# Which states' products GpSimd makes in pass 0 of a selective scan: states 3, 7, 10, 14 or states 4, 9, 14

### Which function is being tuned?

```python
delta = softplus(x @ wd1.T @ wd2.T + wd2_b)      # 512 channels e
A = -exp(A_log)                                  # 512 x 16 states n
Bm, Cm = x @ wB.T, x @ wC.T
def step(h, inp):
    d_l, b_l, c_l, x_l = inp
    h = exp(d_l[:, :, None] * A) * h + (d_l * x_l)[:, :, None] * b_l[:, None, :]
    y_l = einsum('ben,bn->be', h, c_l)
    return (h, y_l)
...
y = ys + x * W_D
y = y * silu(skip)
return resid + y @ out_w.T
```

### What was edited?

Before, the units whose product GpSimd makes were chosen for each pass: states 3, 7, 10 and 14 in pass 0, and 4, 9 and 14 in pass 1. After, they are 4, 9 and 14 in both. Lists that follow from it (`pool_units`, `BEFORE`, the DMA of B's rows, the spreads of B by TensorE, the semaphore counts) follow the same rule. GpSimd makes 6 products in a chunk in place of 7, VectorE 26 in place of 25.

```diff
-    ON_POOL, AHEAD = ((3, 7, 10, 14), (4, 9, 14)), 3
+    ON_POOL, AHEAD = (4, 9, 14), 3
...
-        pool_units = [M for M in range(ALL_UNITS) if M % N in ON_POOL[M % UNITS // N]]
+        pool_units = [M for M in range(ALL_UNITS) if M % N in ON_POOL]
...
-                if n in ON_POOL[p]:
+                if n in ON_POOL:
                     i = BEFORE[M]
                     need(sp, pool_mult, i - B_RING + 1)
...
                 if j == 0:
-                    if n in ON_POOL[p]:
+                    if n in ON_POOL:
                         dve.wait_ge(pool_mult, BEFORE[M] + 1)
                     else:
                         dve.wait_ge(mult_done, M - BEFORE[M] + 1)
```

### What does the profiler show before the change?

How to read it: one execution, slowest core, us unless ns; L and a number is a source line. 1 busy time by engine, 2 the same in 40 slices (tenths; PEclk the granted TensorE clock), 3 DMA queues, 4 the chain that set the end, 5 groups by cost and what they waited for, 6 DMA issues and landing times. The chain is left out here.

```text
span 1961.8 us, 27108 instructions
## 1 busy us (share of the span) xinstructions
PE 1775.7 (91%) x9647; PEld 1395.8 (71%) x9647; DVE 1436.1 (73%) x2211; ACT 1062.6 (54%) x1854; POOL 1067.3 (54%) x637
## 2 busy tenths in 40 slices
PE   6888889898989889677999999999998799999999
PEld 2556566656656566556788888888776588888888
DVE  4899999999999999997766666663443455555555
ACT  5876767778786767676344443342333333343433
POOL 3889899999999898998511111111444411111111
PEclk9998999999999999879999999999999899999999
DMA  6223233332323233250000000000000000000000
GB/s 190 86 82 107 88 102 93 99 96 95 96 87 108 88 100 94 84 195 29 1 1 1 0 0 1 4 18 6 1 0 0 1 12 11 11 11 11 4 15 15
DMA packets 58515, 100.06 MB, mean 51 GB/s; under 512 B 11056, under 2 KB 11184, under 8 KB 58288
## 3 DMA queue, kind: packets, MB, share of 16 engines
q1 hardware_dynamic: 58416, 98.83, 16.0%
HBM read 94.09 MB, written 4.72 MB: 50 GB/s over the span
## 5 line engine op out<-in xcount | busy, mean ns | idle before, releaser
L380 POOL TENSOR_TENSOR m_U<-m_U,m_C 128x1024 f32<-128x1024 f32 x256 | 602.9, 2365 | 43.4 <-DVE m_U L878 33.2
L517 PEld LDWEIGHTS m_y<-ident,m_U 128*128 128x128 f32 x2048 | 252.8, 148 | 118.4 <-issue 72.4
L878 DVE TENSOR_TENSOR_SCAN m_U<-m_dA,m_carry,m_U 128x512 f32<-128x512 f32 x256 | 311.1, 1263 | 6.9 <-ACT m_dA L749 6.3
L517 PE MATMUL m_y<-ident,m_U 128*128 128x128 f32 x2048 | 285.5, 285 | 28.2 <-POOL m_U L380 28.1
L878 DVE TENSOR_TENSOR_SCAN m_U<-m_dA,m_U 128x512 f32<-128x512 f32 x256 | 295.8, 1203 | 15.5 <-ACT m_dA L749 12.2
L749 ACT ACTIVATE m_dA<-high,m_negA 128x512 f32<-128x512 f32 x256 | 172.0, 684 | 80.9 <-DVE m_U L878 80.7
L749 ACT ACTIVATE m_dA<-even,m_negA 128x512 f32<-128x512 f32 x256 | 170.9, 684 | 60.8 <-DVE m_U L878 59.6
L1082 POOL TENSOR_TENSOR SW<-g_Rt 128x1024 f32<-128x1024 f32 x16 | 31.6, 1995 | 264.0 <-ACT g_Rt L1274 264.0
L501 PE MATMUL m_psB<-m_stack,m_pick 128*128 128x512 f32 x200 | 103.1, 515 | 52.0 <-DVE m_U L861 51.7
L1269 ACT ACTIVATE g_sil<-g_psG 128x512 f32<-128x512 f32 x96 | 57.5, 599 | 156.3 <-PE g_psG L1139 156.1
L1594 POOL TENSOR_TENSOR a_rinv<-a_ssq,a_mhalf 128x64 f32<-128x64 f32 x8 | 84.2, 10546 | 100.3 <-DVE a_ssq L1801 100.3
(11 more groups left out here) (346 smaller groups left out, 4402.2 us busy)
## 6 DMA issues: line engine op xcount, KB each, us to landing
m_C<-bc_rows SPq DMA_DIRECT2D x256, 256.0 KB, 3.2
m_B<-bc_rows SPq DMA_DIRECT2D x56, 256.0 KB, 3.5
even<-in_ffn_w SPq DMA_DIRECT2D x16, 256.0 KB, 4.7
out<-res SPq DMA_DIRECT2D x8, 512.0 KB, 2.8
res<-in_x SPq DMA_DIRECT2D x1, 3072.0 KB, 13.1
res<-in_x SPq DMA_DIRECT2D x2, 512.0 KB, 4.3
turned<-in_Wkvqu SPq DMA_DIRECT2D x1, 1024.0 KB, 4.6
high<-in_in_w SPq DMA_DIRECT2D x1, 512.0 KB, 4.8
```

The source lines that it names most:

```text
L380: pool.tensor_tensor(u, u, C[:, M % C_RING, :].unsqueeze(1).to_broadcast([P, PE_E, CHUNK]), ALU.mult).then_inc(hc_ready, 1)
L517: last = nc.tensor.matmul(y[:, t, j * P:(j + 1) * P], U[:, M % U_RING, j, t * P:(t + 1) * P], ident[:, :], start=False, stop=n == N - 1, i ...
L878: nc.vector.tensor_tensor_scan(u, dA[:, s % A_RING, :], u, carry[:, e, n:n + 1] if q else 0.0, ALU.mult, ALU.add).then_inc(scan_done, 1)
```

### How fast was the old version?

| | before |
|---|---|
| median of 3 runs | 1963.33 us (1962.62 to 1963.52) |
| the profiled execution: its time | 1963.52 us |
| its span | 1961.8 us |
| VectorE (DVE) busy | 1436.1 us, 73% of the span |
| GpSimd (POOL) busy | 1067.3 us, 54% |
| TensorE (PE) busy | 1775.7 us, 91% |
| ScalarE (ACT) busy | 1062.6 us, 54% |

### What was predicted before the run?

The prediction took VectorE to set the pace in the state-space stage. Multiplications (9.0 us) and new waits for psB (6.2 us) add 15.2 us to 1963.3, giving 1978.5 us; it expected 1978 us, between 1970 and 1983.

### What happened to the run time?

The kernel now needs 0.87% more time.

| | before | after |
|---|---|---|
| median | 1963.42 us (4 runs, 1962.62 to 1966.30) | 1981.53 us (4 runs, 1980.25 to 1983.23) |
| ratio | 1 | 1.0087, 95% interval 1.0075 to 1.0099 |
| the profiled execution: time, span | 1963.52, 1961.8 us | 1982.55, 1980.7 us |
| VectorE busy | 1436.1 us | 1445.2 us |
| GpSimd busy | 1067.3 us | 1049.9 us |

The kernel became slower by 0.87%: 18.1 us between the medians, 17 us by the ratio. GpSimd lost 17.4 us of work, VectorE gained 9.1 us, and the end moved by twice what VectorE gained.

What follows compares the result with a forecast made beforehand.

Steps and rivals of the forecast that it cites:

- VectorE bounds the state-space block, GpSimd does not: State-space stage: VectorE sets the pace, busy 101.42 of 105 us, and waits for GpSimd's product only 3.5 us.
- One multiplication costs 1.13 us on the path, eight cost 9.0: Pass 0, all 8 chunks: each added VectorE multiplication moves its next scan by 1.13 us, 9.0 us in all.
- The place exposes a wait for psB: Pass 0, behind the gate: without state 4's product VectorE waits 0.88 us for psB in 7 chunks, 6.2 us.
- The first chunk has no gate, so it adds nothing: Pass 0 of the first chunk: no gate to do there, so the 0.88 us wait follows in only 7 chunks.
- The sum: Whole kernel: 9.0 + 6.2 = 15.2 us more, 1978.5 us; later stages start later and are otherwise the same.
- The other side: GpSimd's lateness stands behind VectorE's waits for ScalarE and TensorE; freed slots return over 9.0 us, perhaps 1957 us; faster: 0.04.

Runs made afterwards that it cites:

- the kernel that was 10 us faster: The kernel before, with GpSimd's states in pass 1 set to 3, 9 and 14 in place of 4, 9 and 14: 1954.21 us, ratio 0.9950.

### Why was the prediction right: eight multiplications, and waits for TensorE behind the gate?

The main cause, outright: VectorE is the engine that the state-space block waits for, and the change gave it one more multiplication per chunk (9.0 us) and took away, in pass 0, the multiplication that it did right behind its gate product (the one that multiplies the finished y of a pass by its gate). Without it VectorE reaches its next multiplication before TensorE has filled psB, the PSUM tile into which TensorE spreads a row of B, and waits (6.65 us behind the seven gates). These are 15.65 us. Waits for psB at the start and the end of the block grew by another 4.4 us, 3.3 of them where TensorE had a lower granted clock than before, and 1.0 us of other waits went away. With the multiplications alone (GpSimd with states 3, 9, 14 in pass 0) the kernel took 1972.9 us, 8.4 more than the kernel before on that chip; with the place alone (4, 7, 10, 14) it took 1974.2 us, 9.7 more. Their sum is 18.1 us, and the change measured 18.1 between its medians. That the two agree to a tenth is luck: the place alone has an interval of 6.7 to 13.2 us, and 2.7 us of its longer span lie behind the block, without a known cause.

**VectorE bounds the state-space block, GpSimd does not.** The prediction read this from 101.42 us of VectorE and 99.48 of GpSimd busy in 105, and from the 3.5 us in all that VectorE waits for GpSimd's product. It held: GpSimd lost 17.4 us of work, and VectorE's waits for it went from 3.5 to 3.3 us. The freed time turned into waits of GpSimd for VectorE: in front of the product with C they rose from 33.2 to 51.9 us.

**One multiplication costs 1.13 us on the path, eight cost 9.0.** It held. The run with the multiplications alone measured 8.4 us. The price is the distance between two starts (1.13 us) and not the duration shown (1.21), as the next instruction starts before the record of the first ends. The Trainium skill, page "VectorE: DVE Perf Modes", section on the TRN2 errata, gives an operation with a PSUM source 120 cycles beside its elements at 0.96 GHz; for 1024 elements an estimate by that page is (120 + 1024) / 0.96 = 1192 ns. The trace agrees, with 1196 ns as the mean of the products that read psB in the kernel before.

**The place exposes a wait for psB.** It held, in mechanism and nearly in size. The prediction took 7 chunks at 0.88 us, 6.2 us. After the change six chunks show 0.88, 1.00, 0.88, 1.01, 0.89 and 1.00 us at this place, and the last one 3.47 where 2.48 stood before: together 6.65 us more. The 1.00 stands where the pair of scans in front is the shorter kind (2.35 us, not 2.45), which pass 1 showed before the change too. In the run in which only TensorE's order was changed, the row for state 5 spread before the skip products (TensorE's first matmuls into y for a new pass, which wait for the gate product to have read the old y), the changed kernel's time fell by 13.7 us, with VectorE and GpSimd doing the same work. So the gap comes from TensorE's queue, in which the row stands behind work that waits for the gate. The 13.7 us cover both passes, so they are not the share of this wait in the 18 us.

The Trainium skill, page "Perfetto Trace Analysis", section "Identifying Performance Opportunities", says that the same gap repeated on the engine that should be saturated can mean too little SBUF or PSUM for the next tile. The gap here repeats once per pass, and psB is a single tile that each row overwrites, so that the rule fits at first sight; the runs here show another source, as the gap closed with the same single tile once TensorE's order was changed.

**The first chunk has no gate, so it adds nothing.** This step failed. The wait for psB at state 5 of chunk 0 grew from 1.66 to 4.31 us (first row before, second after, third with the place alone):

```profile
61.33 1.22 DVE L861 TENSOR_TENSOR m_U<-even,m_psB 128x1024 f32<-128x1024 f32 x1 [1.66 <-PE m_psB L501]
63.35 1.22 DVE L861 TENSOR_TENSOR m_U<-even,m_psB 128x1024 f32<-128x1024 f32 x1 [4.31 <-PE m_psB L501]
60.62 1.22 DVE L861 TENSOR_TENSOR m_U<-even,m_psB 128x1024 f32<-128x1024 f32 x1 [1.96 <-PE m_psB L501]
```

It is a real delay. The scans behind this product start at 64.49 us where they started at 62.47, although the product of state 2 began 0.5 us earlier (45.56, not 46.07): 2.5 us. None of it is multiplications, as up to state 5 GpSimd makes one product of the pass in both kernels (state 3 or state 4), and VectorE's additional one comes behind. Of the 2.5 us 0.8 came back later in the pass, where a wait for ScalarE (0.79 us at 81.23 before) is gone. What the prediction left out is that chunk 0 has no gate, but TensorE does the skip products there too, and in the profiled execution after the change it did them late (from 59.67 us, not 58.23), as its granted clock from 56 to 62 us was 0.59 where it was 1.00 before:

```profile
56.00:62.00 6.00, 5.56 (x32) 4.11 (x33) 4.34 (x5) 2.64 (x5) 5.15 (x4) 1.00 0.13 46
```

```profile
56.00:62.00 6.00, 5.88 (x20) 3.84 (x21) 2.34 (x2) 2.51 (x5) 5.26 (x5) 0.59 0.12 46
```

Four matmuls of 128x512 took 3.75 us there after, and 1.96 before. In the run with the place alone the clock in this stretch was 1.00 and the wait 1.96 us: of the growth of 2.65 us, 0.3 is the place and the rest goes with the low clock. In the last chunk it is alike: the wait behind the second gate is 3.64 us where 2.65 stood. There TensorE's eight matmuls ahead of the spread (L517) took 1.91 us after and 1.11 before, and the kernel with the multiplications alone, which has this place as before, shows 3.64 too.

**The sum.** Predicted 15.2 us. In the two profiled runs VectorE's last gate product moved from 923.2 to 942.2 us, by 19.1 before rounding (the spans differ by 18.9). The waits for psB grew by 11.0: 6.65 at the seven gates, 2.65 in the first chunk, 1.0 at the second gate of the last chunk and 0.7 at one product behind it. Those for ScalarE and GpSimd shrank by 0.8 and 0.2. With 9.0 of multiplications this makes 19.0. As VectorE was 0.5 us ahead at the first products, about 0.5 us stay unaccounted for; its scans show means of 1207 and 1269 ns against 1203 and 1263, but 1208 and 1272 also in the kernel that was 10 us faster, so this is not the change's doing. The term that was too small is that of the waits: 6.2 predicted, 10.0 found. That the total still fell into the range owes something to its width.

Between executions of the changed kernel the time goes with the clock: of 21, the two with a mean granted clock of 0.969 took 1977.3 us, the four with 0.961 and 0.962 took 1982.55 to 1983.23. The 13 executions of the kernel before, 1962.57 to 1966.84 us, show no such order.

**The other side.** The prediction's strongest rival, that GpSimd's lateness stands behind VectorE's waits for the other engines and would bring back more than 9 us, is ruled out: the kernel with the multiplications alone frees GpSimd of as many and became slower by 8.4 us, and in the changed kernel the waits for ScalarE went from 18.5 to only 17.7 us, while those for TensorE's psB rose.

### What carries over to other kernels?

Where an engine is full, count what work stands in its queue behind each hand-over, not only how much work it has: a product moved by one place, with every engine's load unchanged, cost 9.7 us here, and the opposite move in the other pass gave 10.3 us, 8.8 of them in waits for the spread rows. When one part of a kernel already has the arrangement that a change brings to another part, its timeline shows the new gap before it is built. Relief for an engine that nobody waits for turns into its own idle time.

### What was not expected of the hardware?

At the start and the end of the block TensorE's granted clock is low for stretches (0.58 of full from 50 to 56 us before, 0.56 from 868 to 879), and one and the same wait of VectorE for it is about 2 us long in one kernel and 4 in another: from 56 to 62 us the clock was 0.59 after the change and 1.00 before it and in the run with the place alone. Levels of 1.2 and 2.4 GHz fit the two durations of the same four matmuls, 3.75 and 1.96 us. In all three TensorE had idle gaps just ahead (2.37 us at 51.6 us after, 1.71 at 52.1 before, 2.24 at 51.2 with the place alone). The end of the block shows the same: in the 7 us ahead of VectorE's last gate product the clock was 0.81 before, and that product waited 5.8 us; with GpSimd's state 4 of pass 1 moved to 3 it was 1.00, and the product waited 4.2. What tips the clock in one kernel and not in the other was not tried.
